# Output products of a cross-attention stage split into f32r parts, with its weight folding moved into the unit loop

### Which function is being tuned?

```python
q = (h @ Wq).reshape(B, T, 16, 128);  k = (ctx @ Wk).reshape(B, S, 8, 128);  v = (ctx @ Wv).reshape(B, S, 8, 128)
k, v = repeat(k, 2), repeat(v, 2)                    # each key and value head serves two query heads
scores = where(mask, q k^T / sqrt(128), -inf)
attn = nan_to_num(softmax(scores))
x = x + (attn v).reshape(B, T, 2048) @ Wo            # h is the normalized x
```

### What does the change do?

- `project_y` becomes 12 f32r matmuls per unit where it was 4 in f32: high o by high weights, high o by low weights, low o by high weights. The low part of o is a new VectorE operation per unit (`low_o`).
- The copy of the transposed probabilities moves from VectorE to ScalarE, ahead of the exponents.
- The folding is done by pairs of heads (16 operations of one PSUM bank each): three pairs of qk ahead of the loop, the other 13 one per step, at its end. The vo folds get a low part as well.
- The halves of h have two buffers, and are made at steps 6 and 7 of each 16 instead of 12.
- The weights of stage 5 are loaded elsewhere in SBUF, the mask during stage 4; the loads of stage 6 are issued in three parts, after the folds, after the last projection, and at the start of stage 6.

```diff
...
+        UNDER_FQ, UNDER_O, UNDER_H = 4, 5, 9
+        loads6, loads6_late, loads6_last = [], [], []
...
+            loads6_late += [(wgu6[:, 0:UNDER_FQ, :, m, :], src[:, 0:UNDER_FQ]), (wgu6[:, UNDER_O:UNDER_H, :, m, :], src[:, UNDER_O:UNDER_H])]
+            loads6_last += [(wgu6[:, UNDER_FQ:UNDER_O, :, m, :], src[:, UNDER_FQ:UNDER_O])]
+        loads6_late = [(wd6[:, E:EB, :], A["L1_ffn_wd_s"].rearrange("(e p) n -> p e n", p=P))] + loads6_late
+        loads6_late += [(wd6[:, 0:E, :], A["L1_ffn_wd"].rearrange("e p n -> p e n"))]
+        loads = [None, loads1, loads2, loads3, loads4, loads5, loads6, loads6_late, loads6_last]
...
+                sync.dma_start(mask_u8, A["mask"]).then_inc(mask_in, 16)
                 pad_rows(sync, 6, E + 1)
...
+            fq_hi = nc.alloc_sbuf_tensor_at("fold_qk_high", [P, NQK], F32R, offset=work_at + 8 * H * D)[:, :].rearrange("p (k h c) -> p k h c", k=KD, h=H)
+            fq_lo = [nc.alloc_sbuf_tensor_at(f"fold_qk_low{k}", [P, H * CD], F32R, offset=even_at + 4 * at)[:, :].rearrange("p (h c) -> p h c", h=H)
+                     for k, at in enumerate((0, FQ_LOW_AT))]
+            o_lo = nc.alloc_sbuf_tensor_at("o5_low", [P, T4], F32R, offset=even_at + 4 * H * CD)[:, :].rearrange("p (h t) -> p h t", h=QUAD)
...
-            hp = nc.alloc_sbuf_tensor_at("h5_parts", [P, NHP], F32R, offset=odd_at + 4 * 2 * QUAD * T4)[:, :].rearrange("p (c k t) -> p c k t", c=2, k=KD)
+            hp = [nc.alloc_sbuf_tensor_at(name, [P, NHP], F32R, offset=at)[:, :].rearrange("p (c k t) -> p c k t", c=2, k=KD)
+                  for name, at in (("h5_parts", odd_at + 4 * 2 * QUAD * T4), ("h5_parts_odd", even_at + 4 * UNDER_O * KD * 2 * P))]
...
-            fold_ops = [("vo", h) for h in range(H)] + [("qk", h) for h in range(H)]
+            FIRST = 3
+            order = [("qk", 0), ("qk", 1), ("qk", 2), ("vo", 0), ("qk", 3), ("vo", 1), ("qk", 4), ("vo", 2), ("qk", 5), ("vo", 3), ("qk", 6),
+                     ("vo", 4), ("qk", 7), ("vo", 5), ("vo", 6), ("vo", 7)]
+            fold_bank = [bank[2], bank[3], bank[4]] + [b_h] * (len(order) - FIRST)
+            made_by = {pair: f + 1 for f, pair in enumerate(order)}
...
+                sync.wait_ge(folded, len(order))
                 load_weights(sync, 6)
                 for g in range(2, NG):
                     sync.wait_ge(o_ps, 16 * (g - 1))
                     load_ctx(g)
+                sync.wait_ge(pj, UNITS)
+                load_weights(sync, 7)
...
                 wait_weights(pe, 5)
-                for f, (kind, h) in enumerate(fold_ops):
-                    if f >= 8:
-                        pe.wait_ge(fold_hi, f - 7)
-                        wait_past(pe, fold_lo, f - 7 - H)
-                    ps, g = b_fold[f % 8], h // (H // KVH)
-                    if kind == "vo":
-                        m = nc.tensor.matmul(ps[:, 0:D], wvT5[:, g, :], wo5[:, h, :], start=True, stop=True)
-                    else:
-                        for k in range(KD):
-                            m = nc.tensor.matmul(ps[:, k * P:k * P + P], wqT5[:, h, k * P:k * P + P], wkT5[:, g, :],
-                                                 start=True, stop=True)
+                def fold(f):
+                    kind, pair = order[f]
+                    if f > FIRST:
+                        pe.wait_ge(fold_lo, f)
+                    ps = fold_bank[f]
+                    for j, h in enumerate((2 * pair, 2 * pair + 1)):
+                        g = h // (H // KVH)
+                        if kind == "vo":
+                            m = nc.tensor.matmul(ps[:, j * D:j * D + D], wvT5[:, g, :], wo5[:, h, :], start=True, stop=True)
+                        else:
+                            for k in range(KD):
+                                m = nc.tensor.matmul(ps[:, (2 * k + j) * P:(2 * k + j + 1) * P], wqT5[:, h, k * P:k * P + P], wkT5[:, g, :],
+                                                     start=True, stop=True)
                     m.then_inc(folded, 1)
-                pe.wait_ge(fold_lo, H)
 
                 def project(p):
+                    h = p % 16
+                    if p < 16:
+                        pe.wait_ge(fold_lo, made_by["qk", h // 2])
                     pe.wait_ge(h_lo, p // 16 + 1)
                     wait_past(pe, pj_sb, p - 1)
-                    terms = [(wt, part, k) for wt, part in ((fq_hi, 0), (fq_hi, 1), (fq_lo, 0)) for k in range(KD)]
+                    terms = [(fq_hi[:, k, h, :], part, k) for part in (0, 1) for k in range(KD)] + [(fq_lo[k][:, h, :], 0, k) for k in range(KD)]
                     for j, (wt, part, k) in enumerate(terms):
-                        m = nc.tensor.matmul(b_proj[p % 2][:, :], wt[:, k, p % 16, :], hp[:, part, k, :], start=(j == 0), stop=(j == len(terms) - 1))
+                        m = nc.tensor.matmul(b_proj[p % 2][:, :], wt, hp[p // 16 % 2][:, part, k, :], start=(j == 0), stop=(j == len(terms) - 1))
                     m.then_inc(pj, 1)
...
-                    wait_past(pe, o_sb, u)
+                    wait_past(pe, o_low, u)
...
+                    if g == 0:
+                        pe.wait_ge(fold_lo, made_by["vo", 2 * q + 1])
+                    terms = [(o_hi, vo_hi, h) for h in range(QUAD)] + [(o_hi, vo_lo, h) for h in range(QUAD)] + [(o_lo, vo_hi, h) for h in range(QUAD)]
                     pe.wait_ge(o_sb, u + 1)
-                    for h in range(QUAD):
-                        m = nc.tensor.matmul(b_y[b // 2][:, b % 2 * D:b % 2 * D + D], oT[:, h, :], fold[:, QUAD * q + h, :],
-                                             start=(opens and h == 0), stop=(closes and h == QUAD - 1), skip_group_check=True)
+                    for j, (part, wt, h) in enumerate(terms):
+                        if j == 2 * QUAD:
+                            pe.wait_ge(o_low, u + 1)
+                        m = nc.tensor.matmul(b_y[b // 2][:, b % 2 * D:b % 2 * D + D], part[:, h, :], wt[:, QUAD * q + h, :],
+                                             start=(opens and j == 0), stop=(closes and j == len(terms) - 1), skip_group_check=True)
                     m.then_inc(o_used, 1)
...
+                for f in range(FIRST):
+                    fold(f)
                 for p in range(QUAD):
                     project(p)
...
+                    if FIRST + i < len(order):
+                        fold(FIRST + i)
...
-                for f, (kind, h) in enumerate(fold_ops):
+                def high_fold(f):
+                    kind, pair = order[f]
                     act.wait_ge(folded, f + 1)
-                    src = b_fold[f % 8][:, 0:D].rearrange("p (k c) -> p k c", k=KD)
                     if kind == "vo":
-                        nc.scalar.activation(fold[:, h, :].rearrange("p (k c) -> p k c", k=KD), src, ACT.Copy).then_inc(fold_hi, 1)
+                        nc.scalar.activation(vo_hi[:, 2 * pair:2 * pair + 2, :], fold_bank[f][:, :].rearrange("p (h n) -> p h n", h=2),
+                                             ACT.Copy).then_inc(fold_hi, 1)
                     else:
-                        nc.scalar.activation(fq_hi[:, :, h, :], src, ACT.Copy, scale=scale).then_inc(fold_hi, 1)
+                        nc.scalar.activation(fq_hi[:, :, 2 * pair:2 * pair + 2, :],
+                                             fold_bank[f][:, :].rearrange("p (k h c) -> p k h c", k=KD, h=2), ACT.Copy, scale=scale).then_inc(fold_hi, 1)
 
                 def high_h(g):
-                    wait_past(act, pj, 16 * g)
-                    nc.scalar.activation(hp[:, 0], hT[:, :, g * T4:(g + 1) * T4], ACT.Copy).then_inc(h_hi, 1)
+                    wait_past(act, pj, 16 * (g - 1))
+                    nc.scalar.activation(hp[g % 2][:, 0], hT[:, :, g * T4:(g + 1) * T4], ACT.Copy).then_inc(h_hi, 1)
 
                 def copy_proj(p):
                     wait_past(act, S_ps, 4 * (p // 4 - 1))
...
                 def copy_oT(u):
                     wait_past(act, o_used, u)
                     act.wait_ge(o_ps, u + 1)
-                    nc.scalar.activation(oT, bank_q[b_oT], ACT.Copy).then_inc(o_sb, 1)
-
-                act.wait_ge(folded, len(fold_ops))
+                    nc.scalar.activation(o_hi, bank_q[b_oT], ACT.Copy).then_inc(o_sb, 1)
+
+                def copy_pT(u):
+                    wait_past(act, o_ps, u)
+                    act.wait_ge(pT_ps, u + 1)
+                    nc.scalar.activation(probT, bank_q[b_pT], ACT.Copy).then_inc(pT_sb, 1)
+
                 high_h(0)
+                for f in range(FIRST):
+                    high_fold(f)
                 for p in range(QUAD):
                     copy_proj(p)
 
                 def body(i, on):
-                    if i % 16 == 12 and i // 16 + 1 < NG:
+                    if i % 16 == 6 and i // 16 + 1 < NG:
                         high_h(i // 16 + 1)
                     if on(3):
                         copy_oT(i - 3)
                     n = ended(i - 3)
                     if n is not None:
```

(124 more changed lines are left out.)

### What did one profiled run look like?

One profiled execution on the slowest core, in us unless ns is written; L12 is line 12 of the kernel. 1 busy time (PEld: TensorE's weight loads), 2 busy tenths in 40 slices (PEclk: granted clock), 3 DMA queues, 4 the chain that ended last, 5 costly groups with the idle time before them and its releaser, 6 DMA issues. The chain is left out here.

```text
span 1472.9 us, 28146 instructions
## 1 busy us (share of the span) xinstructions
PE 1342.9 (91%) x7986; PEld 1062.6 (72%) x7986; DVE 1049.7 (71%) x3484; ACT 795.3 (54%) x2289; POOL 635.1 (43%) x628
## 2 busy tenths in 40 slices
PE   5887899999999999789879999789999999987996
PEld 2565677777777777678757676568888888865885
DVE  5887688888888888758768888444546556466565
ACT  3344566666666666466357777455555555432230
POOL 4442566666666666335424434111221322324455
PEclk9999899999999999999979999899999999998998
DMA  7002000000000000190099100340000100002455
GB/s 256 27 0 88 4 7 7 4 4 5 5 4 5 5 4 5 37 327 31 0 328 336 65 2 2 104 131 1 15 1 1 34 12 5 27 1 80 142 151 205
DMA packets 57619, 90.82 MB, mean 62 GB/s; under 512 B 5408, under 2 KB 52000, under 8 KB 56096
## 3 DMA queue, kind: packets, MB, share of 16 engines
q1 hardware_dynamic: 53680, 79.06, 16.7%
q0 software_dynamic: 3840, 10.56, 2.0%
HBM read 76.95 MB, written 46.86 MB: 84 GB/s over the span
## 5 line engine op out<-in xcount | busy, mean ns | idle before, releaser
L2131 POOL TENSOR_TENSOR arena_odd<-arena_odd,work 128x512 f32<-128x512 f32 x64 | 66.4, 1038 | 235.9 <-DVE work L2064 235.8
L1986 ACT ACTIVATE arena_odd<-arena_odd,work 128x128 f32<-128x128 f32 x256 | 99.6, 390 | 118.1 <-DVE work L2055 118.1
L1027 ACT ACTIVATE work<-bank,work 128x128 f32<-128x128 f32 x256 | 113.6, 454 | 58.1 <-DVE work L1117 58.1
L1077 DVE CUSTOM_DVE_ANT_0 work<-work 128x128 f32<-128x128 f32 x512 | 127.5, 303 | 14.2 <-ACT work L1015 6.3
L1923 PE MATMUL bank<-work,arena_odd 128*128 128x256 f32 x512 | 121.2, 379 | 1.4 <-ACT arena_odd L1993 1.4
L929 PEld LDWEIGHTS bank<-ident,work 128*128 128x128 f32 x768 | 88.5, 141 | 43.5 <-issue 43.5
L929 PE MATMUL bank<-ident,work 128*128 128x128 f32 x768 | 106.6, 275 | 4.8 <-POOL work L1214 2.1
L2049 DVE TENSOR_TENSOR arena_odd<-bank,arena_odd 128x512 f32<-128x512 f32 x64 | 44.2, 691 | 93.7 <-PE bank L1899 93.6
L1923 PEld LDWEIGHTS bank<-work,arena_odd 128*128 128x128 f32 x512 | 96.4, 189 | 17.4 <-ACT arena_odd L1993 2.7
L1890 PE MATMUL bank<-h_parts,fold_qk_parts 128*128 128x512 f32 x384 | 104.0, 407 | 4.1 <-DVE h_parts L2034 4.1
L1614 POOL TENSOR_TENSOR work<-work 128x512 f32<-128x512 f32 x64 | 67.8, 1081 | 91.7 <-DVE work L1649 91.7
(11 more groups left out here) (296 smaller groups left out, 3823.1 us busy)
## 6 DMA issues: line engine op xcount, KB each, us to landing
h_rows<-in_pad_rows SPq DMA_DIRECT2D x16, 2080.0 KB, 32.4
work<-h_rows SPq DMA_DIRECT2D x48, 130.0 KB, 2.3
x_resid<-in_x SPq DMA_DIRECT2D x4, 512.0 KB, 6.1
arena_even<-in_L_xattn_Wq SPq DMA_DIRECT2D x1, 2048.0 KB, 7.7
arena_even<-in_L_xattn_Wo SPq DMA_DIRECT2D x1, 2048.0 KB, 16.7
arena_odd<-in_L_ffn_w_gate_up SPq DMA_DIRECT2D x1, 2048.0 KB, 9.8
arena_odd<-in_wqT SPq DMA_DIRECT2D x1, 2048.0 KB, 8.8
arena_odd<-in_L_xattn_Wo SPq DMA_DIRECT2D x1, 2048.0 KB, 11.2
```

Of the source, the lines that this page charges most:

```text
L1027: a = nc.scalar.activation(prob[:, q % 2, h, :], bank[b_S][:, h * P:h * P + P], ACT.Exp, bias=nmx[:, g:g + 1], scale=rq[:, g:g + 1], accum ...
L1077: t = nc.vector.tensor_tensor_reduce(junk[:, h, :], v, v, 1.0, 0.0, ALU.mult, ALU.add, ssq[:, QUAD * q + h:QUAD * q + h + 1])
L1986: a = nc.scalar.activation(prob[:, u % 4, h, :], prob[:, u % 4, h, :], ACT.Exp, bias=nmx[:, u % 4, h:h + 1], accum_out=z[:, u % 4, h:h + 1])
```

### What were the times without the change?

| | value |
|---|---|
| median of 3 runs | 1473.34 us (1472.88 to 1475.44) |
| profiled execution, its own time | 1474.75 us, span 1472.9 us |
| PE busy, share of the span | 1342.9 us (91%) |
| DVE, ACT, POOL busy | 1049.7, 795.3, 635.1 us |
| L1923, output product, f32 | x512, mean 379 ns |
| L1986, exponents (ACT) | x256, mean 390 ns |
| L1993 and L1980, copies of o and of a projection (ACT) | one each per step, mean 595 and 575 ns |
| L2049, L2055 and L2069, mask, maxima and copy of pT (DVE) | one each per step, mean 691, 686 and 680 ns |
| L2131, scaling of the probabilities (POOL) | x64, mean 1038 ns |
| L2034, low half of h: idle of PE behind it | 4.1 us in all, 2.77 us of it ahead of the first projection |

### What was expected?

The prediction took TensorE to bound the loop of stage 5. It summed 16 (output product) + 3 (start of the stage) + 1 (buffers of h) = 20 us, giving 1453.5 us, with a range of 1445 to 1463 us.

### What happened to the run time?

Run time went down by 0.99%.

The changed kernel takes 1459.76 us (median of 4 runs, 1455.73 to 1461.49) where the kernel before takes 1473.28 us (median of 4). The ratio is 0.9901, with a 95% interval of 0.9878 to 0.9925: 13.5 us faster. The profiled execution took 1461.49 us, span 1459.6 us.

A forecast was written before the change was run, and what follows sets the result against it.

The forecast's parts named there:

- 16 us for the product over 64 steps: Output product in stage 5's loop: f32r saves 0.22 to 0.30 us per step, 14 to 19 us over 64, taken as 16.
- The other engines have room: Stage 5 loop: ScalarE gets a 0.6 us copy on some 2.7 us per step; VectorE trades a copy for a similar subtraction.
- half a microsecond before TensorE wants it: Steady loop of stage 5: the low part of o lands this early, so no new wait was expected.
- The way to the slower side that I gave: Stage 5: chain scores, mask, maxima, low o, output product outlasts TensorE's work; step 5.5 us, kernel about 1484; chance of slower 0.04.
- Scores 15 us sooner: Start of stage 5: with three pairs folded ahead, first scores about 10 us behind the first fold, not 25.25.
- Folds back in the loop 12 us: Stage 5 loop: 13 folds of about 0.9 us each return on TensorE, costing 12 us.
- net gain 3 us: Start of stage 5: scores 15 us sooner, against 12 us of folds inside the loop, with the next mask delayed a little.
- at most the 1.3 us: Stage 5 loop: two buffers for the halves of h remove at most this idle time at three group changes.
- The late loads of stage 6: Weight loads for stage 6: they have some 45 us to land and should not be waited for.

### Why the prediction held, and where its terms were off

The forecast was 1453.5 us, 20 us faster, in a range of 1445 to 1463; the measured time is 1459.76 us, 13.5 us faster. Direction and range held, and so did the main mechanism; a third of the gain did not come.

**Main cause: a shorter output product on the engine that bounds the loop.** Three f32r terms on high and low halves replace f32. The product went from 1.73 to 1.43 us, the steady step of the loop (from the scores of one unit to those of the next) from 5.31 to 5.01 us. With the product alone put back to f32, a step took 5.32 us and the kernel 1470.37 us: the f32r product carries 10.6 of the 13.5 us.

**The term that was mis-sized: 16 us for the product over 64 steps; it is 10.6.** I priced it by the same product in an earlier stage, at 0.12 us per matmul, as 0.22 to 0.30 us per step, and multiplied by all 64. Per steady step that held: against the same kernel with its product in f32, the 47 steps behind the folds took 245.12 us instead of 258.93, 0.29 each. In the other 17 steps and behind them it did not. The first 13 steps, which still carry folds, saved only 1.9 us (74.33 against 76.20); the first three have no output product, and in two of the others TensorE waits 0.24 and 0.41 us for the low part of o (the rest of o behind the rounded high part). The last three steps cost 2.5 us (14.27 against 11.74), the stretch between the last scores and stage 6 another 1.4 (22.28 against 20.85). Stage 6 took another 1.2 us longer, but there the traces differ by as much among themselves. Together: 13.8 and 1.9 less 2.5, 1.4 and 1.2, or 10.6 us.

The Trainium skill, page "FP8 and Floating Point Precision", TensorE Precision Notes, says that a true FP32 product is four passes through the array; three passes where it takes four would make 1.30 us of 1.73, an estimate, and the trace shows 1.43. The Trainium skill, page "VectorE: DVE Perf Modes", section on the TRN2 errata, gives 6 cycles beside the columns of a matmul at 2.4 GHz, an estimate of 1.31 us for 12 of 256 columns; this case measured 0.119 us per matmul, not 0.109.

**The end of the stage was left out of the sum.** I checked the low part of o in the steady step only. In the last steps, which have no projection to cover it, TensorE waits 0.86 us each time, and between the last scores and stage 6 it stands ahead of the normalization on VectorE: against the kernel before, 1.3 and 1.7 us lost. With the low part of o taken first there, the last three steps fell from 14.27 to 11.98 us, near the 11.74 of the f32 product.

**"The other engines have room" held in the steady step, and only with the copy on ScalarE.** VectorE trades a copy of 0.68 us for a subtraction of 0.68. I had the low part of o land half a microsecond before TensorE wants it; it lands 0.43 us before. But the place counts: with the copy of the transposed probabilities kept on VectorE between the maxima and the low part of o, TensorE's weight loads waited for the low part in 49 of the 64 units, 21.0 us in all, against 6 and 5.3 us in the changed kernel; a step took 5.33 us, and the kernel 1476.77 us. One operation more at this place cost the whole gain; a place behind the low part was not tried. The Trainium skill, page "VectorE: DVE Perf Modes", in the same section, gives (N+151)/0.96 ns for an fp32 addition of two tensors, 691 ns at 512 elements; the mask's addition has a mean of 691 ns here. The way to the slower side that I gave, a chain through the low part of o at 5.5 us a step, did not come in the changed kernel; with the copy at that place it is real at 5.33, though not by holding up the exponents, as I had it.

**The start of the stage came out as summed, but not by the overlap.** Scores 15 us sooner: measured 14.4. Folds back in the loop 12 us: with the product in f32 on both sides, the first 13 steps took 76.20 us instead of 64.92, 11.3 more. So the forecast "net gain 3 us" is 3.1 us in the traces, 0.6 of it from the second buffer of h, of which more below. The step that failed is where it comes from: I took the overlap of folds and loop for the gain. With all folds, made by pairs, put ahead of the loop, the scores stood 22.24 us behind the first fold, already 3.0 sooner than the 25.25 before, and the first 13 steps took 13.65 us less than with the overlap. Starting 11.37 us sooner does not pay for that: the overlap loses 2.3 us, about the 2.54 us that TensorE once waits for a fold that ScalarE takes up late in its step. So the agreement of the sum is luck in part. The variant with all folds ahead of the loop ran in 1456.56 us.

**What lies outside the stage.** 1.1 us are lost ahead of the first fold and 2.1 us in stage 6. The first is within what the changed kernel and its variants differ by at that point (941.74 to 943.32 us in five traces, with the same code up to there). In stage 6 about 1.5 us lie in its first products, at a granted clock of 0.64 instead of 0.72, behind a longer stretch of small transposes; that the one caused the other was not tested, the late weight loads run in the same window, and the whole of stage 6 differed by 1.6 us among the five traces (147.95 to 149.53).

**The buffers.** Two buffers for the high and low halves of h, forecast at "at most the 1.3 us" for three changes: with the product in f32, the two steps behind the folds at which h changed took 5.32 us where they took 6.04 and 6.05 before, 0.7 us each, and the third stood 0.6 us above its neighbours before and does not now. That is some 2.1 us, more than the bound; but over the 47 steps behind the folds only 0.75 us of it is left (258.93 against 259.68), as nearly all the other steps grew a little, the steady one from 5.31 to 5.32 us. The late loads of stage 6 were not waited for, as forecast.

### What carries over to other kernels?

Where TensorE bounds a loop, price an f32 product against three f32r terms by a matmul of the same shape in the same trace; but then write down the order of the engine that makes the low half, and check that its last operation lands in time in the steady step and in the steps that lack some of TensorE's cover, first and last. Work of the bounding engine that was moved into the loop returned there in full here (13.65 us for 13 folds and one wait); only idle time that it fills is gained, and each item moved needs a consumer far enough behind it.

### What did the runs show of the hardware that was not expected?

An f32r matmul of 128x256 with a new weight each time ran at 0.119 us (1.43 us for 12) although each weight load shows as 0.19 us: in the records loads overlap one another and the matmuls. And, with the copy of the transposed probabilities back on VectorE, a product that waits in its middle loses more than the wait: its last four matmuls held 0.58 us (1288.46 to 1289.04) where they hold 0.48 in the changed kernel (1267.17 to 1267.65).
